# A pipelined attention and feed-forward kernel: most results finished inside the drain, and a second order for its turns

## The chip, the cores and the metric

The kernel runs on one core of a Trainium2 chip. The metric is the device time of one execution in microseconds (us); a kernel is timed as the median of several executions. TensorE is called PE here, VectorE DVE, ScalarE ACT, GpSimd POOL and SyncE SP, as in the profile. L585 means line 585 of the kernel before.

## What is computed

The input is 8 sequences of 256 tokens with 128 features, in fp32. One block of linear attention (16 heads, a second-order feature map) with a residual and a layer norm comes first. Then come six layers of windowed ("local") attention with a gated feed-forward, and a last residual and layer norm:

```
x = layernorm(x + linear_attention(x))            # the first block
x1 = x
for i in range(6):                                # the local layers
    h = shift_tokens(x)                           # half of the features come from the token before
    q, k, v = split(h @ Wqkv[i])                  # 16 heads of 64
    q, k = rotary(l2norm(q) * qs[i]), rotary(l2norm(k) * ks[i])
    p = softmax(8 * q @ k.T, masked)              # 32 queries see their window and the one before
    x = (p @ v) @ Wo[i] + x
    h = layernorm_gb(shift_tokens(x))
    x = ((h @ W1a[i] + b1a) * gelu(h @ W1g[i] + b1g)) @ W2[i] + b2[i] + x
out = layernorm(x1 + x)
```

## The kernel before

The six local layers take up most of the time. Their work unit is an instance: one sequence in one layer, 48 in all (`INSTANCES`). All engines work through numbered turns. In each turn an engine does a fixed list of jobs, each for another instance: a job with age a in the table `AGE` does in turn g the instance g - a, so a turn holds pieces of up to five instances, and the engines are tied by semaphores (`done[...]`) alone. The first five turns of a layer and the turns behind the last instance (the drain) are written out; between them the turns run in loops. A sequence's 256 tokens are two tiles of 128, so most jobs end in 0 or 1, for the tile.

PE goes through the table `PE_JOBS`, which is its order in a turn, with the PSUM bank of each job; `BANKS` says how many banks a job takes, and `FREED` which job of another engine frees them. Before a job writes its banks, `claim` waits until their last user has been read. The jobs that matter here are:

- `q0 k0 q1 k1 V0 V1`: the projections (L564); `qT0 kT0 qT1 kT1` transpose the rotated and normalised q and k (L394).
- `S0 S1`: the scores. Two matmuls with the mask come first (L576, one for each half of the banks; the second also waits for `evq` and `evk`), then 64 products (L585).
- `PT0 PT1` transpose the probabilities, `AV0 AV1` multiply them with v (L604), `M0 M1` are the output projection (L610), `xf` transposes its sum with the residual, `xnT` the normalised form, `F0 F1 F2` and `Y` are the feed-forward (L622, L628).

ACT empties the PSUM banks and does the functions: `sq`/`sk` are the squares of q and k (L744), `evq`/`evk` copy the transposed q and k to SBUF (L762, L772), `exp0 exp1` are the exponentials (L779), `evxn` scales the transposed normalised x (L891), `lnex` is a logarithm and an exponential which start the inverse roots of a turn (L805, L807), `g0 g1 g2` are the gelu (L901). Exponentials and gelu need two table sets, so a table load stands ahead of the gelu (L932) and one behind it (L907). At a new layer ACT also makes six copies of weights, `wq wk wv wm wf wy`, from a staging buffer to `cur`.

DVE does the rotary products (`rq`, `rk`), the maximum and the subtraction of the scores (`ms0 ms1`, L1150 and L1151), the denominators (`den`), the gating (`st0 st1 st2`, L1195), the residual sums (`xm`, `ya`), the statistics (`bn`), `cl` (L1125), which gathers the sums of squares for `lnex`, and `chain`, the end of the roots. POOL halves the sums of squares (`hq`, `hk`), adds the rotary products (`aq`, `ak`), normalises q and k (`nq`, `nk`, L1319), weighs the probabilities (`pn`, L1325) and takes up the next instance (`take`). SP moves v between SBUF layouts: `windows(t)` issues 8 DMAs for tile 0 and 10 for tile 1.

After the last turn, PE transposes the eight results back (L645, eight short transposes each, in two PSUM slots in turn), DVE adds `x1` to each (L1242), takes the statistics of all 16 tiles (L969, L972), the inverse roots (L957 to L963) and scales the tiles (L978), and SP sends them in two halves (L386).

Of the kernel before, what the change touches and what calls it, by code (L numbers as in the profile page):

```python
# [10 lines left out]
ALU = mybir.AluOpType  # L11
# [67 lines left out]
AGE = {"AV0": 2, "PT1": 2, "q0": 0, "xnT": 3, "qT0": 1, "k0": 0, "kT0": 1, "AV1": 2, "S0": 1, "q1": 0, "qT1": 1,  # L79
# [8 lines left out]
BANKS = {"AV": 2, "PT": 2, "q": 2, "xnT": 1, "qT": 2, "k": 2, "kT": 2, "S": 2, "F": 1, "M": 1, "Y": 1, "V": 2, "xf": 1}  # L88
BANK_OF = dict(PE_JOBS)
FREED = {"AV0": "evO0", "PT1": "evp1", "q0": "rq0", "xnT": "evxn", "qT0": "evq0", "k0": "rk0", "kT0": "evk0",  # L90
         "AV1": "evO1", "S0": "ms0", "q1": "rq1", "qT1": "evq1", "F0": "st0", "kT1": "evk1", "F1": "st1", "F2": "st2",
         "S1": "ms1", "k1": "rk1", "M0": "xm", "Y": "ya", "M1": "xm", "PT0": "evp0", "V1": "evv1", "xf": "xn",
         "V0": "evv0"}
FIRST = ("q0", "k0", "V1")
# [108 lines left out]
def build(nc, x, wq0, wk0, wv0, wo0, weights, scales,  # L203
          c_ident, c_mask, c_rot, c_pick, out):
    with ExitStack() as ctx:
# [57 lines left out]
        rstd = sb("rstd", [P, TILES])  # L263

# [59 lines left out]
        def _(sp):  # L324
# [34 lines left out]
            def turn(step):  # L359
# [17 lines left out]

                windows(1)
                windows(0)
# [11 lines left out]
        def _(pe):  # L391
# [132 lines left out]
            def turn(step):  # L524
# [107 lines left out]
                for place in range(len(jobs)):  # L632
                    run(place)

            flat(pe, turn)

            for s in range(SEQS):
                if s == 0:
                    pe.wait_ge(done["ya"], INSTANCES)
                if s >= 2:  # L640
                    pe.wait_ge(out_taken, s - 1)
                for t in range(TPS):
                    for h in range(2):
                        r = slice(h * HALF, (h + 1) * HALF)
                        last = nc.tensor.transpose(psum[:, s % 2, h * BANK + t * HALF:h * BANK + (t + 1) * HALF],  # L645
                                                   state[r, s, h + t * P:h + (t + 1) * P], ident[r, h * HALF:(h + 1) * HALF])
                last.then_inc(back_turned, 1)


        @block.scalar  # L650
        def _(act):
# [84 lines left out]
            def turn(step):  # L736
# [169 lines left out]
                gelu(2)  # L906
# [26 lines left out]
                keys(1)  # L933
# [5 lines left out]
        def _(dve):  # L939
# [140 lines left out]

            def turn(step):
# [130 lines left out]
                square_sums(0, 1)  # L1212
                scores(0)
                rotate(1, 0)
                denominators(0)
                square_sums(1, 0)
                gated(1)
                gated(0)
                gated(2)
                scores(1)  # L1220
                rotate(1, 1)
                result()
                square_sums(1, 1)
                attended()
                denominators(1)
                layer_stats()
                clamped()
                roots()
                rotary_table()
                rotate(0, 0)  # L1230
                square_sums(0, 0)
                rotate(0, 1)
                chain_back()
# [3 lines left out]
            for s in range(SEQS):  # L1237
                dve.wait_ge(back_turned, s + 1)
# [201 lines left out]
```

## Time and profile before

| | |
|---|---|
| time, median of 3 executions | 1892.01 us (1889.65 to 1894.96) |
| the profiled execution: its time | 1895.7 us |
| its span | 1893.9 us |
| mean granted TensorE clock | 0.983 of full speed |
| PE busy | 1784.0 us, 94% |
| DVE, ACT, POOL busy | 71%, 61%, 67% |

The span runs from the first to the last instruction of the core. A matmul's end is modelled, so a busy PE is not PE at its peak. A row of a timeline gives the start and the duration of one instruction or of several of a kind in a row (xN); the bracket behind it says how long the engine stood idle ahead of it and who let it go on.

### The profile page before, as it was taken

The page shows a single profiled execution, that of the slowest core. Times are in us where ns is not written, and L with a number is a line of the kernel's source. Part 1 is how long each engine was busy: PE and PEld are TensorE (multiplying, and loading weights), DVE is VectorE, ACT ScalarE, POOL GpSimd, SP SyncE. Part 2 cuts the span into 40 slices and gives each one's busy share as a digit, 9 for nine tenths or more (in the row PEclk, how much of TensorE's full clock was granted, in tenths as well). Part 3 has the DMA queues.
Part 4 walks back from the last instruction along what each step waited for, and adds up shares of the span by engine and source line. Part 5 has one row for each costly group of instructions (what it writes and reads, how often), then busy time and mean ns, then how long its engine had stood idle before and what let it go on. Part 6 is the DMA issues. An engine that isn't in the chain of part 4 may idle for free.

```text
span 1893.9 us, 76848 instructions
## 1 busy us (share of the span) xinstructions
PE 1784.0 (94%) x32960; PEld 1303.5 (69%) x32960; DVE 1350.3 (71%) x2080; ACT 1147.6 (61%) x1419; POOL 1269.5 (67%) x740
## 2 busy tenths in 40 slices
PE   8999788899999999999999999999999999999984
PEld 5777445667777777777777777777777777777763
DVE  4566666667877777777777777777777777777754
ACT  5444355556666666666667665666666576666652
POOL 0000287678787787878787787878788787877840
PEclk9999989999999999999999999999999999999997
DMA  3000012232213141222323122321312322131310
GB/s 134 1 0 1 1 44 72 58 102 61 64 46 80 42 141 43 65 60 52 115 59 84 42 71 54 114 70 42 83 42 75 108 59 67 45 81 42 81 46 23
DMA packets 67911, 116.84 MB, mean 62 GB/s; under 512 B 14304, under 2 KB 19552, under 8 KB 66272
## 3 DMA queue, kind: packets, MB, share of 16 engines
q1 hardware_dynamic: 67808, 115.66, 22.6%
q8 instruction: 41, 0.67, 0.1%
q14 instruction: 62, 0.51, 0.1%
HBM read 20.18 MB, written 1.05 MB: 11 GB/s over the span
## 4 chain that ended last, share of the span: by engine, by line
PE 78%; ACT 8%; issue 7%; POOL 4%; DVE 1%; SPq 0%; DMA 0%; ACTq 0%; POOLq 0%; DVEq 0%
PE psum L564 26%; PE psum L394 11%; PE psum L604 9%; PE psum L610 8%; PE psum L585 8%; PE psum L628 3%; ACT kTs L772 3%; PE psum L492 2%; ACT qTs L762 2%; PE psum L576 2%; POOL t L1298 2%; PE psum L471 2%; PE psum L622 2%; PE psum L459 2%; ACT L932 1%
## 5 line engine op out<-in xcount | busy, mean ns | idle before, releaser
L564 PE MATMUL psum<-cur,xs 128*128 128x512 f32 x1152 | 562.5, 612 | 8.5 <-DVE t L1106 3.7
L1298 POOL TENSOR_TENSOR t<-t 128x1024 f32<-128x1024 f32 x192 | 451.8, 2364 | 0.0
L1319 POOL TENSOR_TENSOR t<-t,nrm 128x1024 f32<-128x1024 f32 x192 | 365.7, 1916 | 85.1 <-DVE shift L1140 85.1
L1308 POOL TENSOR_TENSOR sums<-sq 128x512 f32<-128x512 f32 x192 | 245.4, 1278 | 211.2 <-ACT sq L744 211.2
L1104 DVE TENSOR_TENSOR t<-psum,rot_l 128x1024 f32<-128x1024 f32 x192 | 234.7, 1223 | 204.0 <-PE psum L394 154.5
L744 ACT ACTIVATE sq<-psum 128x1024 f32<-128x1024 f32 x192 | 196.8, 1025 | 248.1 <-PE psum L564 244.6
L564 PEld LDWEIGHTS psum<-cur,xs 128*128 128x128 f32 x1152 | 199.5, 193 | 165.5 <-issue 150.4
L1106 DVE TENSOR_TENSOR t<-psum,rot_l 128x1024 f32<-128x1024 f32 x192 | 233.3, 1215 | 0.0
L604 PEld LDWEIGHTS psum<-pT,v 64*64 64x64 f32 x12288 | 188.6, 135 | 50.3 <-issue 50.3
L394 PEld LDWEIGHTS psum<-ident,t 128*128 128x128 f32 x1536 | 177.6, 142 | 64.7 <-issue 58.1
L1325 POOL TENSOR_TENSOR prob<-prob,rden 128x1024 f32<-128x1024 f32 x96 | 182.5, 1901 | 52.3 <-DVE rden L1161 52.2
L610 PEld LDWEIGHTS psum<-oT,cur 128*128 128x128 f32 x1536 | 187.7, 193 | 25.8 <-issue 23.0
L604 PE MATMUL psum<-pT,v 64*64 64x32 f32 x12288 | 199.6, 220 | 6.0 <-issue 4.8
L394 PE MATMUL psum<-ident,t 128*128 128x128 f32 x1536 | 200.9, 274 | 4.1 <-POOL t L1319 3.7
L787 ACT ACTIVATE pT<-psum 128x1024 f32<-128x1024 f32 x96 | 98.7, 1028 | 174.4 <-PE psum L394 174.4
L610 PE MATMUL psum<-oT,cur 128*128 128x128 f32 x1536 | 188.0, 276 | 0.0
L1150 DVE TENSOR_REDUCE mx<-psum 128x16 f32<-128x1024 f32 x96 | 117.5, 1224 | 80.7 <-PE psum L585 80.7
L585 PE MATMUL psum<-kTs,qTs 64*32 64x64 f32 x12288 | 160.4, 228 | 9.3 <-issue 9.3
L585 PEld LDWEIGHTS psum<-kTs,qTs 64*32 64x32 f32 x12288 | 140.9, 106 | 35.6 <-issue 32.9
L754 ACT ACTIVATE v_sb<-psum 128x1024 f32<-128x1024 f32 x96 | 98.4, 1025 | 80.1 <-PE psum L564 79.5
L622 PE MATMUL psum<-xnT,cur 128*128 128x256 f32 (+1 forms) x576 | 144.8, 390 | 0.7 <-ACT xnT L891 0.7
L796 ACT ACTIVATE oT<-psum 128x1024 f32<-128x1024 f32 x96 | 98.4, 1025 | 70.8 <-PE psum L604 70.1
(111 smaller groups left out, 2502.8 us busy)
## 6 DMA issues: line engine op xcount, KB each, us to landing
v<-v_sb SPq DMA_DIRECT2D x576, 128.0 KB, 2.4
v<-v_sb SPq DMA_DIRECT2D x288, 64.0 KB, 2.0
stage<-weights SPq DMA_DIRECT2D x5, 1561.5 KB, 8.0
stage<-weights SPq DMA_DIRECT2D x5, 1024.0 KB, 5.0
cur<-weights SPq DMA_DIRECT2D x1, 1561.5 KB, 10.1
cur<-weights SPq DMA_DIRECT2D x1, 1024.0 KB, 7.7
out<-x_state SPq DMA_DIRECT2D x2, 512.0 KB, 3.2
x_state<-x SPq DMA_DIRECT2D x1, 896.0 KB, 8.7
```

The lines of the kernel that those rows point to most:

```text
L394: last = nc.tensor.transpose(dst[0:src.shape[1], n * P:(n + 1) * P], src, ident[:])
L564: last = nc.tensor.matmul(pair[:, c:c + BANK], xs[:, n * P:(n + 1) * P], cur[:, at + c:at + c + BANK], start=True, stop=True)
L585: last = nc.tensor.matmul(pair[w * WINDOW:(w + 1) * WINDOW, c:c + KEYS], qTs[r, hp, w * WINDOW:(w + 1) * WINDOW], kTs[r, hp, at:at + KEYS] ...
L604: last = nc.tensor.matmul(pair[g * HD:(g + 1) * HD, at:at + WINDOW], v4[r, n, w, hp * HD:(hp + 1) * HD], pT[r, hp, w * WINDOW:(w + 1) * WI ...
L610: last = nc.tensor.matmul(ps[:, n * P:(n + 1) * P], cur[:, C_WO + c * DIM:C_WO + (c + 1) * DIM], oT[:, n, c, :], start=(c == 0), stop=(c = ...
L622: last = nc.tensor.matmul(ps[0:rows, a * SEQ:(a + 1) * SEQ], cur[:, C_W1 + a * DI + c:C_W1 + a * DI + c + rows], xnT[:], start=True, stop= ...
L744: nc.scalar.activation(sq[:, half, :], psum[:, BANK_OF["qk"[half] + str(t)] // 2, :], ACT.Square)\
L1104: nc.vector.tensor_tensor(c1, src.rearrange("p (h d) -> p h d", d=HD), own, ALU.mult)
L1106: nc.vector.tensor_tensor(c2, partner, other, ALU.mult).then_inc(done[name], 1)
L1298: nc.gpsimd.tensor_tensor(t1[:, t, half, :], t1[:, t, half, :], t2[:, half, :], ALU.add)\
L1308: nc.gpsimd.tensor_tensor(sums[:, half], src[:, :, 0, :], src[:, :, 1, :], ALU.add).then_inc(done[name], 1)
L1319: nc.gpsimd.tensor_tensor(r, r, n, ALU.mult).then_inc(done[name], 1)
```

## The change

First, the results of sequences 0 to 6 are finished inside the drain. `turn_back(s)` now stands behind certain PE jobs of turns 50 and 51 (`FINAL_AFTER`), uses one PSUM slot, and waits for the sequence's own `ya`. On DVE `result_of(s)` (the addition and the statistics) stands between the jobs of the last turns, and `norm_of(0, 5)` scales the first five sequences there, which SP sends as soon as they are made. Behind the last turn only sequence 7's transposes, `result_of(7)` and `norm_of(5, 8)` are left.

Second, the orders of all engines, the banks, and the places of the six copies are others. Most of it turns the lists round: where a turn begins has moved and the ages with it. Apart from that, some jobs change places.

```diff
-PE_JOBS = [("AV0", 2), ("PT1", 0), ("q0", 4), ("xnT", 6), ("qT0", 2), ("k0", 0), ("kT0", 6), ("AV1", 2), ("S0", 4),
-           ("q1", 2), ("qT1", 6), ("F0", 0), ("kT1", 4), ("F1", 1), ("F2", 7), ("S1", 2), ("k1", 4), ("M0", 6),
-           ("Y", 7), ("M1", 6), ("PT0", 0), ("V1", 2), ("xf", 7), ("V0", 0)]
+PE_JOBS = [("AV1", 2), ("S0", 6), ("q1", 2), ("qT1", 4), ("kT1", 0), ("F2", 7), ("F1", 6), ("S1", 4), ("F0", 3),
+           ("k1", 0), ("M0", 2), ("Y", 7), ("M1", 2), ("V0", 4), ("PT0", 0), ("xf", 7), ("V1", 2), ("AV0", 0),
+           ("PT1", 2), ("q0", 4), ("xnT", 0), ("qT0", 6), ("k0", 0), ("kT0", 6)]
...
-FIRST = ("q0", "k0", "V1")
+FIRST = ("q0", "k0", "V0")
...
+FINAL_SLOT = 2
+FINAL_USERS = ("qT1", "S1", "V0", "q0")
+FINAL_AFTER = {(50, "AV1"): (0,), (50, "M0"): (1,), (50, "M1"): (2,), (50, "xf"): (3,), (50, "xnT"): (4,), (51, "F2"): (5,), (51, "F0"): (6,)}
+SPLIT = 5
...
+                windows(0)
                 windows(1)
-                windows(0)
...
-                at = slice(c * TILES // 2, (c + 1) * TILES // 2)
+                at = slice((0, SPLIT * TPS)[c], (SPLIT * TPS, TILES)[c])
...
+            def turn_back(s):
+
+                pe.wait_ge(done["ya"], INSTANCES - SEQS + s + 1)
                 if s == 0:
-                    pe.wait_ge(done["ya"], INSTANCES)
-                if s >= 2:
-                    pe.wait_ge(out_taken, s - 1)
+                    for user in FINAL_USERS:
+                        pe.wait_ge(done[FREED[user]], INSTANCES)
+                else:
+                    pe.wait_ge(out_taken, s)
...
+            flat(pe, turn)
+            turn_back(SEQS - 1)
...
                 gelu(1)
                 gelu(0)
-                gelu(2)
                 act.preload_act_table_set(EXP_SET)
                 ffn_weights()
                 query_weights()
                 square(1, 1)
+                exponentials(1)
                 key_weights()
-                exponentials(1)
+                values(0)
                 weights(0)
                 output_weights()
-                result_weights()
                 values(1)
-                values(0)
                 guesses()
                 outputs(0)
                 centred()
                 weights(1)
+                normalised()
                 square(0, 0)
-                normalised()
                 queries(0)
+                result_weights()
                 square(0, 1)
                 keys(0)
+                value_weights()
                 outputs(1)
-                value_weights()
                 square(1, 0)
                 queries(1)
+                keys(1)
                 exponentials(0)
                 act.preload_act_table_set(GELU_SET)
-                keys(1)
+                gelu(2)
...
+            def result_of(s):
+
+                dve.wait_ge(back_turned, s + 1)
...
+                nc.vector.tensor_tensor(x_state[:, at, :].rearrange("p t (h d) -> p t h d", h=2), ps,
+                                        x1[:, at, :].rearrange("p t (h d) -> p t h d", h=2), ALU.add).then_inc(out_taken, 1)
+                dve.wait_ge(out_taken, s + 1)
+                for i in range(s * TPS, (s + 1) * TPS):
+                    ins = nc.vector.bn_stats(stats_f[:, i, :], x_state[:, i, :])
+                link(ins)
+                for i in range(s * TPS, (s + 1) * TPS):
+                    ins = nc.vector.bn_aggr(mv_f[:, i, :], stats_f[:, i, :])
+                link(ins)
...
+                rsqrt(rstd_f[:, 0:n], var[:, 0:n], n)
+                for i in range(first * TPS, end * TPS):
+                    k = i - first * TPS
+                    ins = nc.vector.tensor_scalar(x_state[:, i, :], x_state[:, i, :], mv_f[:, i, 0:1], rstd_f[:, k:k + 1],
+                                                  ALU.subtract, ALU.mult)
...
```

On DVE the turn now begins with `bn`, `cl`, `chain`; besides, `dq1` stands ahead of `den0`, and `st2 st1 st0` take the place of `st1 st0 st2`. On POOL, `hq0 nk1 hk0 nq1 aq0` take the place of `hq0 nq1 hk0 aq0 nk1`.

PE, the looped turn, around the second tile's scores. Before: the rows are `qT1`, `F0`, `kT1`, `F1`, `F2`, the two mask matmuls and the products of `S1`, and `k1`.

```order
L394 MATMUL psum<-ident,t 128x128 [waits done_nq1,done_evk0]
L394 MATMUL psum<-ident,t 128x128 x7
L622 MATMUL psum<-xnT,cur 128x256 [waits done_evxn,done_rk0]
L622 MATMUL psum<-xnT,cur 128x256
L394 MATMUL psum<-ident,t 128x128 [waits done_nk1,done_ms0]
L394 MATMUL psum<-ident,t 128x128 x7
L622 MATMUL psum<-xnT,cur 128x256 [waits done_evxn,done_rk0]
L622 MATMUL psum<-xnT,cur 128x256
L622 MATMUL psum<-xnT,cur 85x256 [waits done_evxn,done_evq1]
L622 MATMUL psum<-xnT,cur 85x256
L576 MATMUL psum<-mask_bf,rows_bf 128x512 [waits done_rq1]
L576 MATMUL psum<-mask_bf,rows_bf 128x512 [waits done_evk1,done_evq1]
```

Now (the line numbers are 7 higher):

```order
L401 MATMUL psum<-ident,t 128x128 [waits done_nq1,done_rq0]
L401 MATMUL psum<-ident,t 128x128 x7
L401 MATMUL psum<-ident,t 128x128 [waits done_nk1,done_rk0]
L401 MATMUL psum<-ident,t 128x128 x7
L626 REGISTER_ALU [waits done_ms0]
L629 MATMUL psum<-xnT,cur 85x256 [waits done_evxn]
L629 MATMUL psum<-xnT,cur 85x256
L629 MATMUL psum<-xnT,cur 128x256 [waits done_evxn,done_ms0]
L629 MATMUL psum<-xnT,cur 128x256
L583 MATMUL psum<-mask_bf,rows_bf 128x512 [waits done_evq1]
L583 MATMUL psum<-mask_bf,rows_bf 128x512 [waits done_evk1,done_evq1]
L592 MATMUL psum<-kTs,qTs 32x64 x64
```

`kT1` follows `qT1` directly, and `F0` has gone behind the products of `S1`. Two of the three parts of F stay between `kT1` and `S1`, as before.

ACT, the same place: squares of q, `evq1`, then before `exp0`, the table load, `evk1`:

```order
L744 ACTIVATE sq<-psum 128x1024 [waits done_hq0,done_q1]
L762 ACTIVATE qTs<-psum 128x1024 [waits done_S0,done_qT1]
L779 ACTIVATE prob<-prob 128x1024 [waits done_ms0]
L932 ACT_TABLE_LOAD
L772 ACTIVATE kTs<-psum 128x8x128 [waits done_S1,done_kT1]
```

Now (the line numbers are 13 higher):

```order
L757 ACTIVATE sq<-psum 128x1024 [waits done_hq0,done_q1]
L775 ACTIVATE qTs<-psum 128x1024 [waits done_S0,done_qT1]
L785 ACTIVATE kTs<-psum 128x8x128 [waits done_S1,done_kT1]
L792 ACTIVATE prob<-prob 128x1024 [waits done_ms0]
L945 ACT_TABLE_LOAD
L914 ACTIVATE gel<-psum,cur 85x256 [waits done_st2,done_F2]
```

`evk1` has moved ahead of `exp0` and of the table load.

DVE, the last turn but one of the drain (step 50), between the statistics of the last instance and `cl`: what stands there now is `bn` (L1224, L1227), `result_of(3)` (L1100 to L1107), `cl` (L1167), and the first product of the roots.

```order
L1224 BN_STATS stats<-psum 128x6
L1227 BN_AGGR ss<-stats 128x2 [waits vchain]
L1227 BN_AGGR ss<-stats 128x2
L1100 TENSOR_TENSOR x_state<-psum,x 128x256 [waits back_turned]
L1104 BN_STATS stats_f<-x_state 128x6 [waits out_taken]
L1104 BN_STATS stats_f<-x_state 128x6
L1107 BN_AGGR mv_f<-stats_f 128x2 [waits vchain]
L1107 BN_AGGR mv_f<-stats_f 128x2
L1167 SCALAR_TENSOR_TENSOR sc<-ss,eps 128x68 [waits done_bn,done_chain,vchain]
L1175 TENSOR_TENSOR tiny<-guess 128x68 [waits done_lnex]
```

The five middle rows (addition, two statistics, two aggregates) are new at this place; before, they stood behind the last turn.

## Rows read from the trace of the kernel before

**Rows 1.** The page: busy time, share of the span and instructions of each engine.
```profile
PE 1784.0 (94%) x32960; PEld 1303.5 (69%) x32960; DVE 1350.3 (71%) x2080; ACT 1147.6 (61%) x1419; POOL 1269.5 (67%) x740
```
**Rows 2.** Waits of PE, 500 to 1760 us: waiter, releaser, us in total, times, longest.
```profile
PE psum L576 <- ACT kTs L772: 28.1, 38, 0.7
```
**Rows 3.** Timeline of PE over one turn: start, us, engine, line, operation, [idle before].
```profile
1116.12 2.07 PE L604 MATMUL psum<-pT,v 64*64 64x32 f32 x128
...
1120.77 0.38 PE L394 MATMUL psum<-ident,xn 128*128 128x128 f32 x2
1120.98 1.04 PE L394 MATMUL psum<-ident,t 128*128 128x128 f32 x8
1121.86 1.88 PE L564 MATMUL psum<-cur,xs 128*128 128x512 f32 x4
1123.58 1.04 PE L394 MATMUL psum<-ident,t 128*128 128x128 f32 x8
...
1126.55 0.39 PE L576 MATMUL psum<-mask_bf,rows_bf 64*128 64x512 bf16 x2
...
1128.52 1.98 PE L564 MATMUL psum<-cur,xs 128*128 128x512 f32 x4
1130.35 1.04 PE L394 MATMUL psum<-ident,t 128*128 128x128 f32 x8
...
1132.08 1.04 PE L394 MATMUL psum<-ident,t 128*128 128x128 f32 x8
...
1134.78 0.39 PE L576 MATMUL psum<-mask_bf,rows_bf 64*128 64x512 bf16 x1
1135.91 0.37 PE L576 MATMUL psum<-mask_bf,rows_bf 64*128 64x512 bf16 x1 [0.74 <-ACT kTs L772]
...
1137.71 1.98 PE L564 MATMUL psum<-cur,xs 128*128 128x512 f32 x4
...
1149.03 1.19 PE L604 MATMUL psum<-pT,v 64*64 64x32 f32 x68
```
**Rows 4.** Timeline of ACT over the same turn.
```profile
1117.28 0.25 ACT L805 ACTIVATE logs<-sc 128x68 f32<-128x68 f32 x1
...
1120.97 1.02 ACT L744 ACTIVATE sq<-psum 128x1024 f32<-128x1024 f32 x1
1121.89 0.56 ACT L891 ACTIVATE xnT<-psum,cur 128x256 f32<-128x256 f32 x1
1122.34 1.02 ACT L762 ACTIVATE qTs<-psum 128x1024 f32<-128x1024 f32 x1
...
1132.37 1.06 ACT L779 ACTIVATE prob<-prob 128x1024 f32<-128x1024 f32 x1
...
1134.74 1.02 ACT L772 ACTIVATE kTs<-psum 128x1024 f32<-128x1024 f32 x1
```
**Rows 5.** Timeline of DVE over the same turn.
```profile
1138.03 1.23 DVE L1150 TENSOR_REDUCE mx<-psum 128x16 f32<-128x1024 f32 x1 [0.60 <-PE psum L585]
...
1148.68 0.56 DVE L1125 SCALAR_TENSOR_TENSOR sc<-ss,eps 128x68 f32<-128x68 f32 x1 [0.49 <-DVE ss L1185]
```
**Rows 6.** Timeline of POOL over the same turn.
```profile
1118.90 3.76 POOL L1319 TENSOR_TENSOR t<-t,nrm 128x1024 f32<-128x1024 f32 x2 [1.80 <-DVE shift L1140]
...
1147.26 1.90 POOL L1325 TENSOR_TENSOR prob<-prob,rden 128x1024 f32<-128x1024 f32 x1 [0.52 <-DVE rden L1161]
```
**Rows 7.** Timeline of DVE at the end of the span.
```profile
1870.50 0.88 DVE L1195 SCALAR_TENSOR_TENSOR uT<-psum,cur,gel 128x256 f32<-128x256 f32 x2 [6.44 <-ACT gel L901]
...
1875.75 3.34 DVE L1242 TENSOR_TENSOR x_state<-psum,x 128x256 f32<-128x256 f32 x8 [0.43 <-PE psum L645]
...
1879.13 3.19 DVE L969 BATCH_NORM_STATS2 stats_f<-x_state 128x6 f32<-128x128 f32 x16
1882.36 1.17 DVE L972 BATCH_NORM_AGGREGATE mv_f<-stats_f 128x2 f32<-128x6 f32 x16
...
1886.07 4.19 DVE L978 TENSOR_SCALAR x_state<-x_state,mv_f,rstd 128x128 f32<-128x128 f32 x16
```

More of the change, by code:

```diff
@@ L74 @@
 TURNS0 = max(AGE0.values()) + 1
-PE_JOBS = [("AV0", 2), ("PT1", 0), ("q0", 4), ("xnT", 6), ("qT0", 2), ("k0", 0), ("kT0", 6), ("AV1", 2), ("S0", 4),
-           ("q1", 2), ("qT1", 6), ("F0", 0), ("kT1", 4), ("F1", 1), ("F2", 7), ("S1", 2), ("k1", 4), ("M0", 6),
-           ("Y", 7), ("M1", 6), ("PT0", 0), ("V1", 2), ("xf", 7), ("V0", 0)]
-AGE = {"AV0": 2, "PT1": 2, "q0": 0, "xnT": 3, "qT0": 1, "k0": 0, "kT0": 1, "AV1": 2, "S0": 1, "q1": 0, "qT1": 1,
[8 rows of a table removed]
-BANKS = {"AV": 2, "PT": 2, "q": 2, "xnT": 1, "qT": 2, "k": 2, "kT": 2, "S": 2, "F": 1, "M": 1, "Y": 1, "V": 2, "xf": 1}
-BANK_OF = dict(PE_JOBS)
[L90 to L93, printed above, removed]
-FIRST = ("q0", "k0", "V1")
+PE_JOBS = [("AV1", 2), ("S0", 6), ("q1", 2), ("qT1", 4), ("kT1", 0), ("F2", 7), ("F1", 6), ("S1", 4), ("F0", 3),
+           ("k1", 0), ("M0", 2), ("Y", 7), ("M1", 2), ("V0", 4), ("PT0", 0), ("xf", 7), ("V1", 2), ("AV0", 0),
+           ("PT1", 2), ("q0", 4), ("xnT", 0), ("qT0", 6), ("k0", 0), ("kT0", 6)]
+AGE = {"AV1": 3, "S0": 2, "q1": 1, "qT1": 2, "kT1": 2, "F2": 4, "F1": 4, "S1": 2, "F0": 4, "k1": 1, "M0": 3, "Y": 4,
[8 rows of a table added]
+BANKS = {"AV": 2, "S": 2, "q": 2, "qT": 2, "kT": 2, "F": 1, "k": 2, "M": 1, "Y": 1, "V": 2, "PT": 2, "xf": 1, "xnT": 1}
+BANK_OF = dict(PE_JOBS)
+FREED = {"AV1": "evO1", "S0": "ms0", "q1": "rq1", "qT1": "evq1", "kT1": "evk1", "F2": "st2", "F1": "st1", "S1": "ms1",
+         "F0": "st0", "k1": "rk1", "M0": "xm", "Y": "ya", "M1": "xm", "V0": "evv0", "PT0": "evp0", "xf": "xn",
+         "V1": "evv1", "AV0": "evO0", "PT1": "evp1", "q0": "rq0", "xnT": "evxn", "qT0": "evq0", "k0": "rk0",
+         "kT0": "evk0"}
+FIRST = ("q0", "k0", "V0")
 TURNS = max(AGE.values()) + 1
@@ L633, in turn @@
                     run(place)
-            flat(pe, turn)
-            for s in range(SEQS):
+                    for s in FINAL_AFTER.get((step.g, jobs[place][0]) if isinstance(step.g, int) else None, ()):
+                        turn_back(s)
+            def turn_back(s):
+                pe.wait_ge(done["ya"], INSTANCES - SEQS + s + 1)
                 if s == 0:
-                    pe.wait_ge(done["ya"], INSTANCES)
-                if s >= 2:
-                    pe.wait_ge(out_taken, s - 1)
+                    for user in FINAL_USERS:
+                        pe.wait_ge(done[FREED[user]], INSTANCES)
+                else:
+                    pe.wait_ge(out_taken, s)
                 for t in range(TPS):
@@ L644, in _ @@
                         r = slice(h * HALF, (h + 1) * HALF)
-                        last = nc.tensor.transpose(psum[:, s % 2, h * BANK + t * HALF:h * BANK + (t + 1) * HALF],
+                        last = nc.tensor.transpose(psum[:, FINAL_SLOT, h * BANK + t * HALF:h * BANK + (t + 1) * HALF],
                                                    state[r, s, h + t * P:h + (t + 1) * P], ident[r, h * HALF:(h + 1) * HALF])
                 last.then_inc(back_turned, 1)
+            flat(pe, turn)
+            turn_back(SEQS - 1)
         @block.scalar
@@ L1210, in result @@
                         ins.then_inc(done["ya"], 1)
[L1212 to L1225, printed above, removed]
                 layer_stats()
+                if isinstance(step.it, int) and step.it == INSTANCES + 2:
+                    result_of(3)
                 clamped()
                 roots()
+                if isinstance(step.it, int) and step.it == INSTANCES + 1:
+                    result_of(0)
+                if isinstance(step.it, int) and step.it == INSTANCES + 2:
+                    result_of(4)
+                if isinstance(step.it, int) and step.it == INSTANCES + 2:
+                    norm_of(0, SPLIT)
                 rotary_table()
@@ L1326, in weigh @@
                                                 ALU.mult).then_inc(done[name], 1)
-                half_sums(0, 1)
-                add(0, 0)
-                normalise(1, 1)
                 half_sums(1, 0)
@@ L1341, in turn @@
                 half_sums(0, 0)
+                normalise(1, 1)
+                half_sums(0, 1)
                 normalise(1, 0)
+                add(0, 0)
             turns(pool, turn)
```

47 lines of the change are left out of this document (34 added, 13 removed), and 16 rows, old and new, of the table AGE.

## The prediction

> **What bounds the kernel now.** The page comes first: PE is busy 94% of the span, DVE, ACT and POOL 61% to 71% [rows 1]. So a gain has to come from a stretch in which PE stands still, or from the ends where it has nothing to do. The table of waits for the looped part comes next. One wait is nearly all of it: the second mask matmul of `S1` waits for ACT's copy `evk1`, 38 times for 28.1 us, 0.74 us each time [rows 2]. It comes once per turn, and there are 48 turns with an `S1`, one for each instance.
>
> The timeline of one turn shows what it costs. From `AV0` to the next `AV0` a turn takes 1149.03 - 1116.12 = 32.91 us [rows 3]. The two scores jobs are the same work, so the one that does not wait is the measure for the other: from its first mask matmul to the next job `S0` takes 1128.52 - 1126.55 = 1.97 us, `S1` 1137.71 - 1134.78 = 2.93 us [rows 3]. The wait costs 0.96 us in a turn, more than the 0.74 us in the bracket, which counts only from the modelled end of the first matmul. The Trainium skill (Perfetto Trace Analysis, "Identifying the Most-Contended Engine") says that matmul busy time is no good measure of what is left in PE, as pipelined instructions look smaller in the trace. By the bracket the gain from this wait would be 48 x 0.74 = 35.5 us, by the starts 48 x 0.96 = 46.1 us; the starts decide here.
>
> Why `evk1` is late stands in ACT's timeline: `kT1` starts on PE at 1132.08 and lasts 1.04 us [rows 3], so its copy could begin at 1133.1. ACT is then in `exp0` (from 1132.37) and the table load behind it, and begins `evk1` at 1134.74 [rows 4]. It ends at 1135.76, and PE goes on at 1135.91 [rows 3], so 0.15 us is the way from an end on ACT to PE.
>
> The end of the span is the other place. From the first addition at 1875.75 to the end of the span at 1893.9 DVE works alone on what is left, 18.15 us [rows 7].
>
> **The S1 wait goes.** `kT1` now follows `qT1`. Eight transposes take 0.88 us from start to start (1120.98 to 1121.86) [rows 3], so `kT1` starts at 1130.35 + 0.88 = 1131.23 and ends at 1132.27. ACT is free for `evk1` where it began `exp0` before, at 1132.37 [rows 4]. The copy ends at 1133.39, and PE may go on at 1133.54. Between `kT1` and `S1` stand two parts of F as before, 1134.78 - 1132.08 = 2.70 us [rows 3]; so `S1` begins at 1133.93, 0.4 us after its copy is there. I take all of it: +46.1 us. Ten of the 48 lie in the fill and the drain, outside the window of [rows 2]; I price them the same.
>
> POOL makes nq1 and nk1 in another order, with nq1 later. From the first normalise at 1118.90, four normalises and two half sums end ahead of `qT1`. A normalise takes 3.76 / 2 = 1.88 us [rows 6]; with a half sum no longer than that, this is 1118.90 + 6 x 1.88 = 1130.2, and `qT1` starts at 1130.35 [rows 3]. It fits even so, hence nothing. `exp0`, `g2`, `F0` come later; their readers `den0`, `PT0` and `Y` have `k1` and `M0` in between, hence nothing, except for DVE's list (first rival).
>
> **A new wait at kT0.** In the new banks `k0` takes the bank of `xnT` and `kT0` those of `qT0`, so they wait for `evxn` and `evq0`. ACT now does `evxn`, squares, `evq0`. `xnT` ends at 1121.15 [rows 3]; `evxn` then runs to about 1121.76, 0.56 us and a start lag of 0.05, and `k0` may start at 1121.91, 0.05 us late. The squares follow 0.45 us after `evxn` began (1122.34 - 1121.89), `evq0` 0.92 us later (1121.89 - 1120.97) [rows 4]: it ends at 1123.59, and `kT0` may start at 1123.74 where it started at 1123.58 [rows 3]. That is 0.16 us in each turn, the 0.05 included: -7.7 us. Ends: 0, if ACT is a little earlier, and 0.36, if the two waits add up and lag once more by 0.15.
>
> **The end of the span.** Behind the last `ya` stay one addition (3.34 / 8 = 0.42), two statistics (2 x 3.19 / 16 = 0.40), two aggregates (0.15), the roots (1886.07 - 1883.53 = 2.54), and 6 of 16 scalings (6 x 4.19 / 16 = 1.57). From the last scaling's end at 1890.26 to the end of the span it is 3.64 us, with less to send now. The sum is 8.7 us instead of 18.15 [rows 7]: +9.4 us.
>
> **What the drain takes up.** A `result_of` is 0.42 + 0.40 + 0.15 = 0.97 us of DVE, a `turn_back` eight transposes of 64 columns on PE; eight of 128 take 0.88, so 0.44 to 0.88 us. Three results (1, 2, 3) stand on the path of the last instance, right ahead of `xm`, `bn` and `cl`. They cost 0 to 2.9 us; I take 2.4, as DVE waits there for PE for part of one. Three `turn_back` (behind `AV1`, `M0`, `F2`) stand on it too: 1.3 us, up to 2.6. `result_of(4)` and `norm_of(0, 5)` are 0.97 + 2.54 + 10 x 0.26 = 6.1 us, in a stretch in which DVE stood idle for 6.44 us until the last gelu [rows 7]; were that cover gone, `st2` would be late by the difference. Results 5 and 6 stand where `F1` and `Y` run. Together -3.7 us, ends 0 and -5.5.
>
> **At nothing:** the six copies (30 instructions at five layer changes) lie on an ACT that is 61% busy; each is at most as long as a 1024-column copy, 1.02 us [rows 4], so all the changes of layer may give or cost 5 us. SP's `windows(0)` now goes ahead of `windows(1)` and no longer behind its wait for `AV1`; its v is used a turn later, 32.91 us. The fill follows the same lists: nothing.
>
> **Sum.** 46.1 - 7.7 + 9.4 - 3.7 = 44.1 us. The profiled execution took 1895.7 us, which gives 1851.6. It lies 3.7 us above the median of the runs, so from the median I predict 1892.0 - 44.1 = 1848 us. From the ends of the costs alone: at best 46.1 + 9.4 = 55.5, 1836.5; at worst 48 x 0.60 + 9.4 - 5.5 = 32.7, 1859.
>
> **Rivals.** (1) DVE becomes a second bound. `F0` now comes after `S1`, and its gating ahead of `ms1`, which began 0.3 us after the products before [rows 3, 5]. So `ms1` and all behind it down to `cl` start about 1.7 us later against `S1`, while PE's own way to `AV0` grows by `F0` alone, about 0.88. That eats 0.8 us of the room between the end of `cl` at 1149.24 [rows 5] and the next `lnex` at 1117.28 + 32.91 = 1150.19 [rows 4], which is 0.95. It leaves 0.15 us, plus what DVE waited in that stretch (0.49 ahead of `cl`). If the chain is 0.4 us beyond that room, a turn gives back half of its 0.80: 48 x 0.40 + 5.7 = 25 us, 1867.
>
> (2) The same chain is over by more. `cl` took 0.56 us and ended at 1149.24, 0.08 after `pn1` on POOL at 1149.16 [rows 5, 6]: it seems to end when POOL's weighing ends, and as `pn1` waits for `den1`, a late `den1` moves both in full. The Trainium skill (SBUF — State Buffer, "Who interferes with whom") calls the port pair that DVE and POOL share an exclusive lock, on which the second one blocks until the first is through; that agrees with this row. With `den1` late by 1.5 us beyond the room, a turn loses 1.5 - 0.80 = 0.70 us, and 48 x 0.70 - 5.7 = +28: 1920, slower. It decides from 0.80 + 5.7 / 48 = 0.92 us beyond the room. For it speaks that the chain runs through four engines; against it, that DVE had idle time ahead of several of its steps there (0.60 ahead of `ms1`).
>
> (3) The change does not take the wait away: `kT1` or `evk1` is held by something in POOL's or ACT's new order that the rows before do not show, and only the end of the span gains, 9.4 - 3.7 = 5.7 us: 1886.
>
> **How the numbers follow.** About 0.3%, 5.7 us, is what a measurement of this kernel can tell from no change. The forecast has 0.68, rival (1) 0.17, (2) 0.09, (3) 0.06. Faster: the forecast and (1), 0.85; the same: (3), 0.06; slower: (2), 0.09. The range reaches from the best end, 1836, to just beyond rival (1), 1871, and leaves out (2), (3), and a little at both ends.
>
> **What would show it.** Right: no wait of `S1` for `kTs` in the looped turns, both scores jobs near 1.97 us, a turn of about 32.1 us, a small wait of L401 for ACT's `qTs`, and about 9 us from the first addition behind the last `ya` to the end. Rival (1): waits of `qT0` for POOL's normalise in every turn. Wrong: the mask matmul still waiting, a turn above 32.9 us, or a drain that is longer by the 9 us that the end gives.

## The result and the profile after

The changed kernel takes 1884.25 us, median of 19 runs (1877.37 to 1890.11), the kernel before 1892.41 beside it. The ratio is 0.9954, 95% interval 0.9943 to 0.9965: faster by 0.46%, where 2.3% were forecast. 1884 lies outside the range of 1836 to 1871.

The page of the changed kernel, busy time of each engine, hardly differs from [rows 1]; its mean granted clock fell from 0.983 to 0.974:

```profile
PE 1785.1 (95%) x32960; PEld 1309.3 (70%) x32960; DVE 1356.3 (72%) x2092; ACT 1153.2 (61%) x1419; POOL 1269.5 (67%) x740
```

The waits of PE in the looped part, 500 to 1760 us, are these (waiter, releaser, us in total, times, longest; [rows 2] has them before):

```profile
PE psum L401 <- ACT xn L893: 11.4, 4, 2.9
PE psum L611 <- ACT pT L800: 9.1, 4, 2.5
PE psum L401 <- POOL t L1366: 4.4, 4, 1.2
```

The wait of `S1` for `evk1` is gone, and nothing took its place in every turn. What there is comes four times: the looped part holds four changes of layer.

PE's timeline over a turn between them, against [rows 3] (L583 is the mask matmul, L571 a projection, L611 `AV`; start, us, engine, line):

```profile
756.80 0.39 PE L583 MATMUL psum<-mask_bf,rows_bf 64*128 64x512 bf16 x2
...
783.90 1.93 PE L571 MATMUL psum<-cur,xs 128*128 128x512 f32 x4
785.67 1.09 PE L401 MATMUL psum<-ident,t 128*128 128x128 f32 x8
...
788.70 0.39 PE L583 MATMUL psum<-mask_bf,rows_bf 64*128 64x512 bf16 x2
...
796.06 0.39 PE L583 MATMUL psum<-mask_bf,rows_bf 64*128 64x512 bf16 x2
...
797.90 1.13 PE L629 MATMUL psum<-xnT,cur 128*128 128x256 f32 x4
```

From `S0` to `S0` it is 788.70 - 756.80 = 31.90 us, where it was 32.91; `S1` takes 797.90 - 796.06 = 1.84 us and not 2.93. `kT0` starts 1.77 us behind the start of `k0` (it was 1.72), so the new wait at kT0 is at most 0.05 us.

Of the 47 distances from one `S0` to the next, 33 lie between 31.8 and 32.4 us. Five are the fill and one the drain; the other eight stand in pairs, with one usual turn between the two of a pair, at the four layer changes of the loop: 35.4 and 38.9, 35.9 and 38.9, 36.0 and 38.8, 35.8 and 38.9 us. Against 31.91, the usual turn, these eight lose 298.7 - 8 x 31.91 = 43.4 us. That is more than what is missing of the forecast gain (44.1 less the 8.2 of the medians, 35.9). The balance shows where (us, by the starts of `S0` in one profiled execution of each kernel; e3 is an experiment below):

| stretch | before | after | e3_both |
|---|---|---|---|
| start of the span to the first `S0` | 250.0 | 252.8 | 252.9 |
| the first 5 distances | 183.3 | 173.8 | 168.8 |
| the other 42 | 1387.1 | 1386.9 | 1345.0 |
| last `S0` to the end of the span | 73.4 | 68.5 | 70.0 |

**The turn of 38.9 us.** DVE's timeline at the first one (the bracket is the idle time before it and who ended it):

```profile
736.90 1.22 DVE L1202 TENSOR_REDUCE den<-prob 128x16 f32<-128x1024 f32 x1
738.15 0.25 DVE L1203 RECIPROCAL rden<-den 128x16 f32<-128x16 f32 x1
741.53 0.49 DVE L1224 BATCH_NORM_STATS2 stats<-psum 128x6 f32<-128x128 f32 x2 [3.12 <-issue]
742.06 0.18 DVE L1227 BATCH_NORM_AGGREGATE ss<-stats 128x2 f32<-128x6 f32 x1
743.77 0.18 DVE L1227 BATCH_NORM_AGGREGATE ss<-stats 128x2 f32<-128x6 f32 x1 [1.53 <-issue]
```

The same `bn` one turn earlier, where only the short inner loop jumps:

```profile
706.35 0.49 DVE L1224 BATCH_NORM_STATS2 stats<-psum 128x6 f32<-128x128 f32 x2 [0.34 <-issue]
```

PE's timeline behind it:

```profile
742.16 1.88 PE L571 MATMUL psum<-cur,xs 128*128 128x512 f32 x4
746.97 0.50 PE L401 MATMUL psum<-ident,xn 128*128 128x128 f32 x2 [2.92 <-ACT xn L893]
748.53 1.94 PE L401 MATMUL psum<-ident,t 128*128 128x128 f32 x8 [1.06 <-POOL t L1366]
750.27 3.62 PE L571 MATMUL psum<-cur,xs 128*128 128x512 f32 x4
753.68 1.19 PE L401 MATMUL psum<-ident,t 128*128 128x128 f32 x8
```

And the stretches of 5 us there (busy us of PE, PEld, DVE, ACT and POOL with their instructions, granted clock, DMA share, GB/s):

```profile
745.00:750.00 5.00, 1.97 (x9) 1.70 (x10) 1.44 (x5) 3.91 (x6) 3.94 (x2) 0.72 0.01 2
750.00:755.00 5.00, 5.00 (x28) 2.66 (x29) 2.95 (x3) 2.10 (x3) 3.33 (x3) 0.60 0.00 0
```

DVE stands, that is, does nothing, for 3.12 and 1.53 us with nothing to wait for, 4.65 together. The first stand is exactly where its new list has the jump back to the top of the layer loop, between `den1` and `bn`; the second follows three instructions later. Behind `bn` hang `cl`, the roots, and by `xn` and POOL's normalise `xnT` and `qT0`; PE stands for 2.92 and 1.06 us. After that pause the granted clock falls to 0.72 and 0.60, so part of it at the lower level of 1.2 GHz, and four projections take 3.62 us where they take 1.88.

The Trainium skill (Runtime: NRT & Kernel Launch, "Instruction fetch mechanics") says that a taken branch to a target outside the pages at hand forces a fetch before the engine can go on. The trace agrees: the near jump of the inner loop shows 0.34 us, the far one 3.12. And the DMA view has one packet in 738 to 741.5 us, of 8 KB, on a queue for instructions; it starts at 739.5. In 706 to 713, around the near jump, it has none:

```profile
q14 instruction: 1, 0.01, 0.8%
```

DVE goes on 2.0 us behind the start of this packet. So it is at every far jump of DVE in the looped part, four each in before, the change, e1 to e4, e7 and e12: 1.9 to 2.2 us from the start of such a packet to the end of the stand. The view does not say for which engine a packet is.

**The turn of 35.4 us.** SP's own queue at the first one:

```profile
654.49 0.59 SPq L380 DMA_DIRECT2D v<-v_sb  x1
655.13 1.87 SPq L383 DMA_DIRECT2D v<-v_sb  x3
657.77 0.37 SPq L348 DMA_DIRECT2D stage<-weights  x1
658.34 0.34 SPq L349 DMA_DIRECT2D stage<-weights  x1
658.87 0.33 SPq L350 DMA_DIRECT2D stage<-scales  x1
659.53 0.56 SPq L380 DMA_DIRECT2D v<-v_sb  x1
...
662.69 2.71 SPq L383 DMA_DIRECT2D v<-v_sb  x3
```

ACT's timeline and then PE's:

```profile
664.28 1.06 ACT L792 ACTIVATE prob<-prob 128x1024 f32<-128x1024 f32 x1 [0.61 <-DVE prob L1193]
671.68 1.02 ACT L767 ACTIVATE v_sb<-psum 128x1024 f32<-128x1024 f32 x1 [6.35 <-DMA v<-v_sb]
672.60 1.02 ACT L800 ACTIVATE pT<-psum 128x1024 f32<-128x1024 f32 x1
```

```profile
670.06 1.88 PE L571 MATMUL psum<-cur,xs 128*128 128x512 f32 x4
673.86 2.34 PE L611 MATMUL psum<-pT,v 64*64 64x32 f32 x128 [1.92 <-ACT pT L800]
```

SP's turn now begins between the two windows of an instance, and the load of the next layer's weights (2.6 MB) stands where the turn ends. The transfers of `windows(0)` are issued behind it, until 665.4, and read `v_sb` until 671.6. `values(0)` overwrites `v_sb` and waits 6.35 us until they have read it (in e3, where they are early, it waits 3.99 us there for PE's `V0`), and behind it in ACT's list waits `evp0`, for which PE's `AV0` stands. The Trainium skill (DMA: Bandwidth & Descriptors, "Two DMAs through the same engine are not ordered") says that descriptors of one queue start in order on a DMA engine. The trace agrees: its DMA packets of 8 and 12 KB, which are the load's, start from 658.8 to 666.0, and the 448 packets of 2 KB that are those of `windows(0)` only behind them, from 666.7 to 670.7, though the first was issued at 659.5.

**The end.** DVE's timeline, against [rows 7] (L1100 is the addition in `result_of`, L1118 the scaling in `norm_of`):

```profile
1860.28 0.42 DVE L1100 TENSOR_TENSOR x_state<-psum,x 128x256 f32<-128x256 f32 x1 [2.10 <-PE psum L655]
...
1866.89 0.48 DVE L1237 SCALAR_TENSOR_TENSOR uT<-psum,cur,gel 85x256 f32<-85x256 f32 x1 [0.24 <-DVE x_state L1118]
...
1871.99 0.98 DVE L1250 SCALAR_TENSOR_TENSOR state<-psum,cur,xmT 64x256 f32<-64x256 f32 x2 [1.45 <-issue]
1873.55 0.42 DVE L1100 TENSOR_TENSOR x_state<-psum,x 128x256 f32<-128x256 f32 x1 [0.57 <-PE psum L655]
...
1877.22 1.63 DVE L1118 TENSOR_SCALAR x_state<-x_state,mv_f,rstd_f 128x128 f32<-128x128 f32 x6
```

From the first addition behind the last `ya` to the end of the span (1882.1) it is 8.55 us; 8.7 was forecast, 18.15 it was. From the last `S0` to the end of the span it is 4.9 us less than before; the two terms gave 9.4 - 3.7 = 5.7. The path behind the last `S0`, from start to start (us):

| piece | before | after | e4_keys | e8_drain |
|---|---|---|---|---|
| last `S0` to the last but one `ya` | 37.67 | 36.24 | 35.62 | 37.16 |
| to the last `cl` | 4.13 | 6.54 | 4.12 | 6.35 |
| to the last `ya` | 12.08 | 15.61 | 12.15 | 16.59 |
| to the end of the span | 19.56 | 10.10 | 19.68 | 10.08 |

The three results ahead of `cl` take the 2.4 us that were put down. But from `cl` to the last `ya` it is 3.5 us more. `result_of(4)` begins only after DVE has waited 2.10 us for PE's transposes, and the scalings behind it end at 1866.6, so the first gating (L1237) comes 10.5 us behind `cl`, where it came 8.2 behind it; `result_of(5)` stands ahead of the next.

### The profile page after: what moved, and what is told of

The parts are those of the page before. It is cut to its first block and busy times, and to the rows that moved or that the text cites. A ratio compares the mean times of both kernels' runs of the same rounds, so it can differ in the third digit from the quotient of the medians.

```text
span 1882.1 us, 76948 instructions
## 1 busy us (share of the span) xinstructions
PE 1785.1 (95%) x32960; PEld 1309.3 (70%) x32960; DVE 1356.3 (72%) x2092; ACT 1153.2 (61%) x1419; POOL 1269.5 (67%) x740
## 5 line engine op out<-in xcount | busy, mean ns | idle before, releaser
L571 PE MATMUL psum<-cur,xs 128*128 128x512 f32 x1152 | 566.9, 616 | 12.3 <-issue 7.1
L571 PEld LDWEIGHTS psum<-cur,xs 128*128 128x128 f32 x1152 | 206.3, 196 | 170.2 <-issue 157.3
L611 PEld LDWEIGHTS psum<-pT,v 64*64 64x64 f32 x12288 | 189.8, 135 | 62.5 <-issue 62.5
L611 PE MATMUL psum<-pT,v 64*64 64x32 f32 x12288 | 200.7, 220 | 17.9 <-ACT pT L800 12.5
L629 PE MATMUL psum<-xnT,cur 128*128 128x256 f32 (+1 forms) x576 | 149.2, 396 | 1.0 <-DVE prob L1193 0.7
L1192 DVE TENSOR_REDUCE mx<-psum 128x16 f32<-128x1024 f32 x96 | 117.1, 1220 | 38.4 <-PE psum L592 38.2
L1316 POOL TENSOR_TENSOR x<-xn,one 128x256 f32<-128x256 f32 (+1 forms) x8 | 4.9, 614 | 193.6 <-DVEq L1061 193.6
```

The source lines that it names most:

```text
L571: last = nc.tensor.matmul(pair[:, c:c + BANK], xs[:, n * P:(n + 1) * P], cur[:, at + c:at + c + BANK], start=True, stop=True)
L611: last = nc.tensor.matmul(pair[g * HD:(g + 1) * HD, at:at + WINDOW], v4[r, n, w, hp * HD:(hp + 1) * HD], pT[r, hp, w * WINDOW:(w + 1) * WI ...
```

## The experiments

Twelve kernels in three jobs, four runs each, beside the kernel before at 1892.6 to 1893.5 us. All compute the same; only orders and places differ. "Turns" are distances from `S0` to `S0` at the layer changes in the loop.

| run | base and edit | us | ratio, 95% interval | turns |
|---|---|---|---|---|
| e1_sp | the change, SP's list as before | 1862.97 | 0.9846 (0.9825 to 0.9868) | 31.9 and 38.2 to 39.2 |
| e2_dve | the change, DVE's list turned back | 1856.04 | 0.9806 (0.9783 to 0.9829) | 35.5 to 35.9 and 32.3 to 32.5 |
| e3_both | both | 1838.05 | 0.9703 (0.9685 to 0.9722) | 31.9 and 32.3 |
| e4_keys | before, `keys(1)` moved | 1837.38 | 0.9701 (0.9682 to 0.9720) | 31.9 and 32.6 |
| e5_tail | e3 without the new drain | 1842.18 | 0.9732 (0.9712 to 0.9753) | 31.9 and 32.4 |
| e6_sp4 | e4, SP's list as in the change | 1838.29 | 0.9719 (0.9694 to 0.9744) | 32.0 and 32.6 |
| e7_dve4 | e4, DVE's list turned as in the change | 1863.88 | 0.9855 (0.9836 to 0.9874) | 32.0 and 38.4 to 39.0 |
| e8_drain | e4 and the drain | 1836.43 | 0.9704 (0.9686 to 0.9721) | 31.9 and 32.6 |
| e9_copies | e3, ACT's copies where they were | 1840.64 | 0.9718 (0.9700 to 0.9736) | 31.9 and 32.4 |
| e10_v | e2, V0 and V1 exchanged | 1843.97 | 0.9741 (0.9722 to 0.9760) | 32.0 and 32.4 |
| e11_drain2 | e8, results at other places | 1835.67 | 0.9696 (0.9677 to 0.9714) | 31.9 and 32.6 |
| e12_jump | e4, DVE's jump ahead of `rotate(0, 0)` | 1837.47 | 0.9701 (0.9676 to 0.9725) | 31.9 and 32.2 |

**e1_sp, e2_dve, e3_both: the places of the turn's boundary, put back.**

```diff
-        "aq0": 0, "dv0": 1, "dv1": 0}        # e1, e3
+        "aq0": 0, "dv0": 0, "dv1": 0}
-                windows(0)
                 windows(1)
+                windows(0)
-                layer_stats() ... rotate(0, 1)   # e2, e3: this block from the top of DVE's turn
                 square_sums(0, 1) ... denominators(1)
+                layer_stats() ... rotate(0, 1)   # to its end; ages dk0 to den1 one more
```

> The changed kernel with SP's list as before: windows(1) first, then windows(0), both of the same turn, so that the load of the next layer's weights comes behind both. Theory (the place of the turn's boundary in the lists costs the layer changes): the wait of ACT's v_sb for the DMA v (33.2 us in 5 places in the changed kernel) goes, and with it the four turns of 35.4 to 36.0 us; the four turns of 38.8 to 38.9 us stay, as they come from DVE. 4 x 4 = 16 us less than the changed kernel: about 1868. Rival (the six copies of weights, placed anew on ACT, cost the layer changes): both kinds of long turn stay, about 1884. Second rival (SP's order is no cost, v only comes late because the DMA queues are full): the wait moves to another tile, 1880 to 1888.

> The changed kernel with DVE's list turned back: it begins its turn at square_sums(0, 1) as before, and layer_stats to rotate(0, 1) stand at its end; the order of the work on DVE is the same, only the place where the loop jumps back is another. Theory: in the changed kernel DVE stands for 3.1 us ahead of bn and 1.5 us ahead of the sum behind it with nothing to wait for, once at each layer change, on the chain that ends in qT0; with the jump between rk0 and dk0 this goes, and with it the four turns of 38.8 to 38.9 us. 4 x 7 = 28 us less than the changed kernel: about 1856; the turns of 35.4 to 36.0 stay. Rival (the six copies on ACT cost the layer changes): both kinds of long turn stay, about 1884. Second rival (DVE is late there for another reason, the stand is only where it shows): the stand moves to dk0 and a turn of 36 to 39 us stays, 1876 to 1884.

> Both edits together, on SP and on DVE: everything else of the changed kernel, the six copies on ACT among it, stays. Theory: all eight long turns go and the layer changes cost about as little as in the kernel before; 1884 - 16 - 28 = 1840. Rival (the six copies): the layer changes still cost some 11 us each, 1884. If the two losses overlap or one takes the place of the other, 1850 to 1868.

Each edit took away its own kind of long turn and left the other; both together took away both. The order of the work on PE, ACT and POOL is the change's in all three, the six copies with it. e1 gave 21 us and not 16: the fill is shorter too, its second to fifth distances sum to 139.7 us instead of 144.8. e3's waits of PE over the same 500 to 1760 us:

```profile
PE psum L401 <- POOL t L1366: 1.4, 4, 0.3
PE psum L592 <- issue: 1.2, 1, 1.2
PE psum L401 <- ACT xn L893: 0.9, 1, 0.9
PE psum L611 <- issue: 0.8, 1, 0.8
```

**e4_keys: the S1 wait alone.**

```diff
+                keys(1)
                 exponentials(0)
                 act.preload_act_table_set(GELU_SET)
-                keys(1)
```

> The kernel before with one line moved: ACT's keys(1) ahead of exponentials(0); nothing else of the change. Theory: the wait of S1 for evk1 is worth about 1 us in every turn, by itself, and no layer change costs more than before: kT1 starts where it did, so evk1 ends at about 1134.2 in the time of the turn shown, ahead of S1; 48 x 0.96 = 46 us less than before, about 1846, and exp0 1 us later costs nothing. Rival (the gain of a turn needs the whole new order): S1 or another job waits for exp0 or its readers in place of evk1, 1870 to 1892.

One moved line gives 55.8 us, more than the 46 expected: a turn takes 31.88, and the first five distances sum to 168.3 us instead of 183.3 (the first `S0` comes 2.1 us later). The rival is out.

**e6_sp4, e10_v: what makes the moved load cost something.**

> The kernel before with keys(1) ahead of exponentials(0) (1837.4 us), and SP's list as the change has it: windows(0) of the turn before first, then windows(1), so that the load of a layer's weights stands between the two windows of one instance. Nothing else of the change. Theory (this place of the load by itself costs some 4 us at each of four layer changes, whatever the order on the other engines): turns of 35 to 36 us at four layer changes, 4 x 4 to 1 x 25 us more (the two lists apart gave 16 expected and 18 to 25 measured): 1853 to 1862. Rival (the loss needs the change's order on ACT and PE as well): 1836 to 1840.

The theory of this run missed. In the order of before, the same place of the load costs nothing. ACT's timeline in e6 at the first layer change shows why; SP issued the load at 650.15 and the last transfer of `windows(0)` until 657.6:

```profile
657.21 1.06 ACT L779 ACTIVATE prob<-prob 128x1024 f32<-128x1024 f32 x1 [0.83 <-DVE prob L1151]
660.76 1.03 ACT L787 ACTIVATE pT<-psum 128x1024 f32<-128x1024 f32 x1 [2.50 <-PE psum L394]
662.49 1.02 ACT L754 ACTIVATE v_sb<-psum 128x1024 f32<-128x1024 f32 x1 [0.70 <-PE psum L564]
664.58 1.03 ACT L754 ACTIVATE v_sb<-psum 128x1024 f32<-128x1024 f32 x1 [1.06 <-PE psum L564]
```

Here `values(1)` comes first and `values(0)`, which writes over what `windows(0)` reads, at 664.58, 7.0 us behind the last issue. In the changed kernel `values(0)` comes first and could have begun some 4 us behind the last issue (e3 has it 3.99 us behind the exponentials, which end in the changed kernel when the last issue does); the transfers needed 6.2. So the new theory: the load and the exchange of V0 and V1 cost together what neither costs alone.

> The changed kernel with DVE's list turned back (1856.0 us; its turns of 35.5 to 35.9 us stay), and V0 and V1 exchanged: PE makes V1 first, as in the kernel before, and ACT copies values(1) where it copied values(0), and the other way round. SP's list stays as in the change, with the layer's load between the two windows. Theory (formed after the run in which the moved load alone cost nothing): the load makes the transfers of windows(0) land some 6 us late, and this only hurts because ACT's values(0), which writes over what they read, was moved ahead of values(1); some 2.7 us later it has nothing to wait for. The long turns go, 1856 - 16 = 1840. Rival (the late v itself holds AV0, whatever ACT's order): the turns of 35.5 stay, 1856.

With V1 first again and nothing else, the turns of 35.5 us are gone. The whole looped part has one wait of ACT for these transfers left, where the changed kernel has 26.8 us in four:

```profile
ACT v_sb L767 <- DMA v<-v_sb: 1.0, 1, 1.0
```

The median is 5.9 us above e3's and 4 above what was expected; the profiled execution, the fastest of the four, shows 1.9 of it in the 42 turns, and the rest is open.

**e7_dve4, e12_jump: DVE's jump alone, at two places.**

> The kernel before with keys(1) ahead of exponentials(0) (1837.4 us), and DVE's list turned as the change has it: it begins its turn at layer_stats, so the jump back of the layer loop stands between den1 and bn; the order of the work on DVE is the same as before. Nothing else of the change. Theory (the stand at this jump, ahead of bn, costs 6 to 7 us at each of four layer changes by itself): four turns of 38 to 39 us, 25 to 28 us more, 1862 to 1865. Rival (the loss needs the change's order as well, or the stand at the jump is short without it): 1836 to 1842.

> The kernel before with keys(1) ahead of exponentials(0) (1837.4 us), and DVE's list turned to a third place: it begins its turn at rotary_table and rotate(0, 0), so the jump back of the layer loop stands between roots and rotate(0, 0), where DVE waits 3 to 4 us for PE's q0 and ACT's square in every turn. Theory (the stand at the jump has about one size, some 3 us from the last instruction handed to DVE, and costs only what no wait or queued work covers): it is covered here, 1836 to 1839. Rival (the stand costs its size wherever the jump is on the chain to qT0, which this place is too): four turns of 35 us or more, 1850 to 1865.

In the order of before, turning DVE's list as the change does costs 26.5 us by itself. DVE's waits in e7 in the looped part (of the 15 places of the first row four, of 3.1 to 3.2 us, are far jumps):

```profile
DVE stats L1182 <- issue: 16.0, 15, 3.2
DVE ss L1185 <- issue: 5.9, 4, 1.6
```

And in e12, where the jump stands ahead of the rotary table:

```profile
DVE rot_l L1086 <- issue: 13.1, 4, 3.4
```

The stand is as long there, 13.1 us in four, and costs nothing: the rotation behind it waits for PE in every turn anyway, 39 times for 129.0 us in e4, and 35 times for 116.5 us in e12. The four waits that are gone, 12.5 us, are those that the stand covers. Ahead of the jump of the kernel before, DVE works on two rotations of 1.2 us each, and the stand shows as 0.3 to 1.0 us (before, e3, e4). There the packet of instructions starts while the rotations still run, in the kernel before at 730.0, 1.2 us ahead of their end. So its size is some 3 us, and its price is set by what covers it.

**e5_tail, e8_drain, e11_drain2: the drain.** e5 has the end of the kernel before, e8 puts the change's drain into e4, e11 moves its results:

```diff
-FINAL_AFTER = {(49, "AV1"): (0,), (49, "M0"): (1,), (49, "M1"): (2,), ...
+FINAL_AFTER = {(49, "AV0"): (0,), (49, "xnT"): (1,), (49, "AV1"): (2,), ...
```

> The kernel with both lists turned back (1838.1 us) without the new drain: all eight results are transposed back, added, normalised and sent behind the last turn, as in the kernel before. Theory: the drain is worth what the prediction's terms said, 9.4 - 3.7 = 5.7 us, and what the distance from the last S0 to the end of the span showed, 73.4 - 68.5 = 4.9: 1843. Rival (the last turns are shorter in the new order by themselves, and what the inserts take there eats the gain): 1836 to 1839.

> The kernel before with keys(1) ahead of exponentials(0) (1837.4 us), and the change's drain put into its order: results 0 to 6 are transposed back on PE behind AV1, M0, M1, xf, xnT, F0 and F2 of the last turns and added on DVE at the corresponding places, five results are normalised and sent early, the last three behind the last turn. Lists and their boundaries stay as before. Theory: S1's wait and the drain add up, 1837.4 - 5.7 = 1832, below both kernels. Rival (the last turns gave the time already): 1835 to 1838.

> The kernel before with keys(1) ahead of exponentials(0) and the drain (1836.4 us), with the results of the drain at other places: results 0, 1 and 2 are all added in the 6.6 us in which DVE waited for the first of them, and result 3 behind the roots, so that no result stands between the last but one ya and its xm, bn and cl. Theory: the three results there took 3 x 0.97 us of the path; without them 1836.4 - 2.9 = 1833 to 1834. Rival (the path of the last turns runs elsewhere, over PE and the gelu): 1836 to 1837.

e5 is 4.1 us above e3, but by the starts only 72.1 - 70.0 = 2.1 us of it lie behind the last `S0`; the rest is nearly all in the fill, which the drain does not touch. In e4's order the drain gave 1.0 us in the median, where 5.4 were expected, and 71.6 - 70.2 = 1.4 behind the last `S0`; e11 gave 0.8 more, where 2.4 to 3.4 were expected. Neither can be told from nothing by these runs. In e8 three results stand between the last but one `ya` and `cl` on DVE, as the prediction had it for the change:

```profile
1801.69 0.98 DVE L1250 SCALAR_TENSOR_TENSOR state<-psum,cur,xmT 64x256 f32<-64x256 f32 x2 [2.57 <-PE psum L635]
1802.70 0.42 DVE L1100 TENSOR_TENSOR x_state<-psum,x 128x256 f32<-128x256 f32 x1
...
1808.04 0.23 DVE L1167 SCALAR_TENSOR_TENSOR sc<-ss,eps 128x68 f32<-128x68 f32 x1
```

From that `ya` to `cl` it is 6.35 us; in e4 it is 1804.11 - 1799.99 = 4.12. The three results cost 2.2 us there. From `cl` to the last `ya` it is 4.4 us more than in e4 (the table at the end of the result), and ahead of the last but one `ya` 1.5: together 8.2 of the 9.6 us that the end gives. In e11 the 2.2 are gone (4.13 from `ya` to `cl`), but from `cl` to the last `ya` it takes 16.28, as in e8.

**e9_copies.**

```diff
+                key_weights()
                 exponentials(1)
-                key_weights()
...
                 output_weights()
+                result_weights()
```

> The kernel with both lists turned back (1838.1 us), but ACT's copies of key_weights, result_weights and value_weights at the places that they have in the kernel before (key ahead of exponentials(1), result behind output_weights, value behind outputs(1)). Theory (the copies' places are nearly nothing, as the prediction had it, within 5 us): 1836 to 1842. Rival (the new places are what keeps the layer changes at 0.4 us in this kernel): four layer changes that cost 2 us or more each, 1846 or above.

(`value_weights` likewise behind `outputs(1)`.) The layer changes stay at 32.3 to 32.5 us: the copies' places are worth less than can be told, 2.6 us in the medians.

## Why the prediction was wrong

- **The S1 wait goes: right.** A turn takes 31.90 us instead of 32.91, 0.96 forecast. e4 shows that the one moved line does it.
- **A new wait at kT0: too dear.** 7.7 us were put down; at most 0.05 x 48 = 2.4 came.
- **The fill at nothing, the S1 wait priced there as in the loop: wrong by some 5 to 8 us, to the good side.** In e3 the start and the first five distances are 11.6 us shorter than before, in e5, whose fill is the same, 9.3, where the two terms allow 5 x 0.80 = 4. e4 has 12.9 with one moved line. Two rows of before and e4 point at why. From 250 to 440 us PE waits for `evk1` 6 times before, 6.1 us in all and 1.5 at the longest, and once for 0.9 us in e4: the wait is longer there than the 0.74 of the loop. And the granted clock from 250 to 370 us is 0.91 before and 0.97 to 1.00 in e4, so before more of it ran at 1.2 GHz instead of 2.4. What each is worth was not separated.
- **The end of the span and the drain: right in kind, too large.** The end took 8.55 us (8.7 were worked out), but what the drain takes up cost 5.9 and not 3.7. The term of 2.4 for three results held. What failed is the cover for `result_of(4)` and `norm_of(0, 5)`: of the 6.44 us in which DVE stood idle the first 2.10 go by before result 4 is turned back. Behind the last `S0` the drain is worth 1.4 us (e8) to 2.1 (e5), and the 4.9 of the changed kernel hold 1.4 us ahead of the last but one `ya` too, the S1 wait of the last turn among them.
- **The six copies at nothing: right** (e9). But the sentence went on that all the changes of layer "may give or cost 5 us", and that is the step that failed: they cost 43.4. The bound was worked out from the copies alone. What else stands at a layer change, the load on SP and the jump on each engine, was moved by the turned lists, and no term held it.
- **"SP's `windows(0)` now goes ahead of `windows(1)` ... its v is used a turn later": failed.** It asked who reads the late transfer's target, `AV0`, and not who writes over its source. ACT's `values(0)` does: it stands 6.35 us, 2.4 more than in e3, and the turn loses 3.5 to 4.1. Nor was it seen that the load of the weights had come between the two windows. e1 and e10 each take this loss away, by SP's list or by the order of V0 and V1.
- **DVE's list: taken as merely turned.** No sentence priced the jump's new place ahead of `bn`. In the trace of before the stand could be read as about 1.0 us behind two rotations; its size without them could not, but a bound could: 1.0 plus the 2.4 us of work that covered it. On the chain to `qT0` that is four times 3 us and what follows. e2 takes it away, e7 makes it.
- **The rivals:** none of the three. (1) and (2) had the right chain, `cl` to `qT0`, but a cause in every turn. (3) gave 1886 for another reason than what happened, as the wait did go.

With the two boundaries put back, the change takes 1838 us, 10 below the forecast of 1848. By the balance above e3 is 57.2 us shorter than before (55.1 by the medians), where the sum was 44.1: the 42 turns give 42.1 instead of 42 x 0.80 = 33.6, the fill some 8 us more, the end 3.5 instead of 5.7 + 0.8. So the errors of the sum apart from the layer changes, some 13 us together and to the good side, hid part of their 43.4 in the time of the changed kernel and did not cancel it.

## What to carry over

Turning a cyclic list moves more than names and ages: everything that hangs on the turn's boundary, the loop's jump and what is loaded there, moves against the work, so price these places by the events that come rarely and not by the steady turn. For a transfer that comes later, ask for the next writer of its source as well as for the reader of its target, and what is queued behind that writer. And when a change of many parts rests on one wait, look for the single line that ends it: here `keys(1)` ahead of `exponentials(0)` gave as much as the repaired change.

## Not expected of the hardware

DVE's stand at a far jump back was 3.1 to 3.4 us in four kernels (the change, e1, e7, e12), with 1.4 to 1.7 us more three instructions on where nothing covered that (not in e12); at a near jump it was 0.34. And a short pause of PE can cost more than its length: the turn with the 1.92 us ahead of `AV0` took 35.42 us, 3.5 more than the usual 31.91. Behind the pause the granted clock was 0.66 in this stretch (the columns as in the stretches above), so part of it ran at 1.2 GHz instead of 2.4:

```profile
675.00:680.00 5.00, 5.00 (x76) 3.76 (x70) 0.85 (x4) 2.75 (x4) 3.77 (x2) 0.66 0.00 0
```
